# Swin block, two dynamic convolutions, Swin block: edge tiles earlier, upper conv features in the first block's drain, weight folds in the conv layers

### Which function is being tuned?

```python
def swin(x):                       # layer 0: windows of 8, shift 4; layer 3: windows of 7, shift 3
    xn = roll(ln(x) * g + b, (-shift, -shift))
    q, k, v = window_partition(xn) @ qkv_w + qkv_b         # 6 heads of 16
    attn = softmax(q * scale @ k.T + rel_bias + mask)      # mask differs from 0 in edge windows only
    x1 = x + roll(window_merge((attn @ v) @ proj_w + proj_b), (shift, shift))
    return x1 + gelu((ln(x1) * g2 + b2) @ w1 + b1) @ w2 + bias2

def dyn_conv(x):                   # layers 1 and 2
    pf0 = relu(x @ W1.T + b1)
    pf = pf0 @ W2.T + b2
    mask = softmax(pf @ mask_token.T, over all pixels)     # 8 masks
    mwf = (mask.sum(0) * pf).sum(over pixels)
    conv_w = (mwf @ Wh.T + bh).reshape(32, 32, 3, 3)       # one filter set per image
    xp = quick_gelu(x @ Wd.T + bd)
    return quick_gelu(conv3x3(xp, conv_w)) @ Wu.T + bu + x

x = swin(x); x = dyn_conv(x); x = dyn_conv(x); x = swin(x)   # x: 16 x 56 x 56 x 96
```

### Which lines change?

The first block's order of windows becomes 20 inner, 13 edge, 16 inner, so quad 6 and quad 8 hold windows of more than one kind, and the image's upper half is complete after quad 8. The relu and gelu features of the upper halves of both images (convolution layer 0) are computed in steps 13 to 15 of the first block; the relu tile gets a buffer of its own and the tile after the convolution borrows one. In steps 13 and 14 VectorE normalises before it makes the final sum. The warming matmuls of steps 14 and 15 go; the block matrices move from step 13 to step 15; the two folds of the last block's weights move to the layers, between pooled features and filters. The shift DMAs of a half now wait for that half alone. The functions left out of the diff pass these calls on or are empty for the last block.

```diff
@@ -34,13 +34,16 @@
-    def __init__(self, window, shift):
+    def __init__(self, window, shift, inner_first=None):
         self.window, self.shift = window, shift
...
         self.quads = -(-self.windows // TILES)
-        self.order = sorted(range(self.windows), key=self.kind_of_window)
+        by_kind = sorted(range(self.windows), key=self.kind_of_window)
+        inner = [w for w in by_kind if self.kind_of_window(w) == 0]
+        edge = [w for w in by_kind if self.kind_of_window(w) > 0]
+        self.order = inner[:inner_first] + edge + inner[len(inner[:inner_first]):]
@@ -308,6 +311,7 @@
     EARLY = 2
+    UPPER_PLACED = 9
     FULL = N == SLOT
@@ -429,6 +433,8 @@
             pe.wait_ge(x_cut, j + 1)
+            if j == 0:
+                pe.wait_ge(weights.folded, 3)
             if 0 < j < 4:
@@ -581,10 +587,17 @@
                 key(k + 1)
                 value(k + 1)
+            if k == QUADS + 1 and to_image:
+                take_y(k - 3)
+                later.front_on_pe(pe, banks[4], 0)
             if earlier:
                 mlp_out(k - 2)
-            if placed and to_image and k > QUADS:
+            if k == QUADS + 1 and to_image:
+                later.relu_on_pe(pe, banks[6], 1)
+            if k == QUADS + 2 and to_image:
                 take_y(k - 3)
+                later.front_on_pe(pe, banks[1], 1)
+                later.blocks_on_pe(pe, banks[0])
             if here:
                 attend(k, 0)
@@ -600,6 +613,9 @@
             if prev:
                 xn2_transposed(k - 1)
+            if k == QUADS and to_image:
+                pe.wait_ge(y_placed, UPPER_PLACED)
+                later.relu_on_pe(pe, banks[6], 0)
             if k == -1:
                 if from_image:
@@ -623,10 +639,6 @@
                 later.order_rel(pe, banks[6])
-            if k == QUADS:
-                later.fold_on_pe(pe, [banks[2], banks[3], banks[4]])
-            if k > QUADS and to_image:
-                keep_warm(2, banks[1])
@@ -702,6 +714,9 @@
             if prev:
                 xn2_t_copy(k - 1)
+            if k == QUADS:
+                later.relu_on_act(act, banks[6], 0)
+            if prev:
                 gelu(k - 1, 0)
             if here:
@@ -711,6 +726,10 @@
             if prev:
                 gelu(k - 1, 2)
+            if k == QUADS:
+                later.front_on_act(act, banks[4], 0)
+                later.relu_on_act(act, banks[6], 1)
+                later.front_on_act(act, banks[1], 1)
             if after:
                 exp(k + 1, 0)
@@ -952,10 +971,12 @@
             if after:
                 v_copy(k + 1)
-            if earlier:
+            if earlier and k < QUADS:
                 finish(k - 2)
             if prev:
                 normalise2(k - 1)
+            if earlier and k >= QUADS:
+                finish(k - 2)
             if ahead and from_image:
                 copy_x(k + 3)
@@ -969,8 +990,8 @@
                 later.add_masks(dve, banks[6])
-            if k == QUADS:
-                later.fold_on_dve(dve, [banks[2], banks[3], banks[4]])
+            if k == QUADS + 2:
+                later.blocks_on_dve(dve, banks[0])
             if k == QUADS - 2:
@@ -1111,14 +1132,69 @@
             .to_broadcast([P, LAYERS, GROUP, MASKS]),
-            self.unit_columns[:, :].unsqueeze(1).unsqueeze(3).to_broadcast([P, LAYERS, GROUP, MASKS]), ALU.mult)
+            self.unit_columns[:, :].unsqueeze(1).unsqueeze(3).to_broadcast([P, LAYERS, GROUP, MASKS]), ALU.mult
+            ).then_inc(self.columns_copied, 1)
+
+
+class Features:
+
+
+    def __init__(self, nc, ctx, image, weights):
+        def sem(label):
+            return nc.alloc_semaphore(f"conv_{label}")
+
+        self.image, self.weights = image, weights
+        self.relu = ctx.enter_context(nc.sbuf_tensor("conv_relu", [P, IMAGES, HALVES, UNIT], F32))
+        self.relu_in, self.relu_done = sem("relu_in"), sem("relu_done")
+        self.front_in, self.front_done = sem("front_in"), sem("front_done")
+
+    def order(self, n):
+
+        if n == 0:
+            return [(b, h) for h in range(HALVES) for b in range(IMAGES)]
+        return [(b, h) for b in range(IMAGES) for h in range(HALVES)]
+
+    def use_of(self, n, b, h):
+        return IMAGES * HALVES * n + self.order(n).index((b, h))
+
+    def half_on_pe(self, pe, bank, n, b, h, kind):
+        for c in range(GROUP):
+            first = UNIT_ROWS * (GROUP * h + c)
+            last = pe.matmul(bank[c * DOWN:(c + 1) * DOWN, 0:UNIT], self.weights.w_front[:, n, kind, :],
+                             self.image[0:C, b, first:first + UNIT_ROWS, 0:SIDE], start=True, stop=True)
+        return last
+
+    def relu_on_pe(self, pe, bank, n, b, h):
+        use = self.use_of(n, b, h)
+        if use == 0:
+            pe.wait_ge(self.weights.loaded, DMA * len(self.weights.parts))
+        else:
+            pe.wait_ge(self.relu_done, use)
+        self.half_on_pe(pe, bank, n, b, h, 1).then_inc(self.relu_in, 1)
+
+    def front_on_pe(self, pe, bank, n, b, h):
+        use = self.use_of(n, b, h)
+        if use > 0:
+            pe.wait_ge(self.front_done, use)
+        self.half_on_pe(pe, bank, n, b, h, 0).then_inc(self.front_in, 1)
+
+    def relu_on_act(self, act, bank, n, b, h):
+        act.wait_ge(self.relu_in, self.use_of(n, b, h) + 1)
+        act.activation(self.relu[:, b, h, :], bank[:, 0:UNIT], ACT.Relu, bias=self.weights.b_front[:, n, 1:2]
+                       ).then_inc(self.relu_done, 1)
+
+    def front_on_act(self, act, bank, n, b, h):
+        act.wait_ge(self.front_in, self.use_of(n, b, h) + 1)
+        act.activation(self.weights.front[:, b, h, :, 1:1 + SIDE],
+                       bank[:, 0:UNIT].rearrange("p (y x) -> p y x", y=UNIT_ROWS),
+                       ACT.Gelu_apprx_sigmoid, bias=self.weights.b_front[:, n, 0:1]).then_inc(self.front_done, 1)
...
-    def __init__(self, conv, last, consts):
-        self.conv, self.last, self.consts = conv, last, consts
+    def __init__(self, conv, last, consts, features):
+        self.conv, self.last, self.consts, self.features = conv, last, consts, features
...
@@ -1245,7 +1341,7 @@
     w_conv = borrow(IMAGES, OUTPUTS)[0:OUTPUTS].rearrange("p (b o) -> p b o", b=IMAGES)
-    relu = borrow(IMAGES, HALVES, UNIT).rearrange("p (b h u) -> p b h u", b=IMAGES, h=HALVES)
+    relu, relu_done, front_done = features.relu, features.relu_done, features.front_done
     row_max = sb("row_max", [P, 1])
...
@@ -1332,26 +1422,16 @@
     def _(pe):
-        def front_half(out, n, b, h, kind):
-            for c in range(GROUP):
-                first = UNIT_ROWS * (GROUP * h + c)
-                last = pe.matmul(out[group(c), 0:UNIT], w_front[:, n, kind, :],
-                                 image[0:C, b, first:first + UNIT_ROWS, 0:SIDE], start=True, stop=True)
-            return last
-
-        def features(n, b, h):
-            use = half_of(n, b, h)
+        def both(n, b, h):
             if n > 0:
                 pe.wait_ge(up_added, ADDS * (n - 1) + UNITS * b + GROUP * (h + 1))
-            if use > 0:
-                pe.wait_ge(relu_done, use)
-            front_half(relu_ps, n, b, h, 1).then_inc(relu_in, 1)
-            if use > 0:
-                pe.wait_ge(front_done, use)
-            front_half(front_ps, n, b, h, 0).then_inc(front_in, 1)
+            features.relu_on_pe(pe, relu_ps, n, b, h)
+            features.front_on_pe(pe, front_ps, n, b, h)
...
             pe.wait_ge(relu_done, IMAGES * HALVES * (n + 1))
+            if n == 0:
+                pe.wait_ge(weights.columns_copied, 2)
             for b in range(IMAGES):
@@ -1446,6 +1526,10 @@
             pool_features(n)
+            if n == 0:
+                last.fold_beta2(pe, relu_ps)
+            else:
+                last.fold_beta1(pe, relu_ps)
             hyper(n)
@@ -1457,37 +1541,32 @@
             if n + 1 < LAYERS:
-                features(n + 1, 0, 0)
-                features(n + 1, 0, 1)
+                pe.wait_ge(last.folded, 2)
+                both(n + 1, 0, 0)
+                both(n + 1, 0, 1)
                 up(pe, n, *fourth)
-                features(n + 1, 1, 0)
-                features(n + 1, 1, 1)
+                both(n + 1, 1, 0)
+                both(n + 1, 1, 1)
                 logits(n + 1)
...
         for b in range(IMAGES):
-            for h in range(HALVES):
-                features(0, b, h)
+            features.relu_on_pe(pe, relu_ps, 0, b, 1)
+            features.front_on_pe(pe, front_ps, 0, b, 1)
         logits(0)
...
     def _(act):
-        def features(n, b, h):
-            use = half_of(n, b, h)
-            act.wait_ge(relu_in, use + 1)
+        def both(n, b, h):
             if n > 0:
                 act.wait_ge(pooled_done, n)
-            act.activation(relu[:, b, h, :], relu_ps[:, 0:UNIT], ACT.Relu, bias=b_front[:, n, 1:2]
-                           ).then_inc(relu_done, 1)
-            act.wait_ge(front_in, use + 1)
```

(60 more changed lines are left out.)

### What does the profiler show before the change?

How to read it: one execution, slowest core, us unless ns; L and a number is a source line. 1 busy time by engine, 2 the same in 40 slices (tenths; PEclk the granted TensorE clock), 3 DMA queues, 4 the chain that set the end, 5 groups by cost and what they waited for, 6 DMA issues and landing times.

```text
span 499.3 us, 15680 instructions; the slowest of 8 cores (492.0 to 499.3 us)
## 1 busy us (share of the span) xinstructions
PE 462.6 (93%) x6459; PEld 325.5 (65%) x6459; DVE 355.0 (71%) x1253; ACT 311.7 (62%) x534; POOL 286.5 (57%) x413
## 2 busy tenths in 40 slices
PE   6789999999979998888988888999999999999995
PEld 4466677776657775634343456777777777777783
DVE  6878777788847885512543869888888888888761
ACT  1468777778755777162252045777777777778761
POOL 5558598666526542054085238877777777766431
PEclk9999999999997999997999779999999999999998
DMA  6415600000000000034061000000000000000000
GB/s 133 128 14 135 121 5 3 3 2 1 3 1 3 3 3 0 2 86 118 1 154 51 0 3 3 13 14 15 15 14 13 15 15 14 13 15 15 15 13 24
DMA packets 15322, 14.93 MB, mean 30 GB/s; under 512 B 10160, under 2 KB 14036, under 8 KB 14932
## 3 DMA queue, kind: packets, MB, share of 16 engines
q1 hardware_dynamic: 11884, 11.08, 8.9%
q0 software_dynamic: 1536, 2.50, 2.0%
q10 hardware_dynamic: 1832, 0.37, 0.5%
HBM read 6.38 MB, written 2.41 MB: 18 GB/s over the span
## 4 chain that ended last, share of the span: by engine, by line
PE 83%; DVE 9%; POOL 3%; issue 2%; ACT 2%; DMA 1%; ACTq 0%; POOLq 0%; DVEq 0%
PE bank L558 14%; PE bank L568 11%; PE bank L420 9%; PE bank L505 7%; PE bank L515 7%; PE bank L492 5%; PE bank L480 5%; PE bank L463 4%; PE bank L470 4%; PE bank L534 4%; PE bank L1433 4%; PE bank L1338 1%; PE bank L635 1%; PE bank L1298 1%; DVE image L1307 1%
## 5 line engine op out<-in xcount | busy, mean ns | idle before, releaser
L743 POOL TENSOR_TENSOR first_prob<-first_prob,first_row_max 128x512 f32<-128x512 f32 (+1 forms) x39 | 38.6, 993 | 43.6 <-DVE first_row_max L895 43.4
L743 POOL TENSOR_TENSOR last_prob<-last_prob,last_row_max 128x392 f32<-128x392 f32 x48 | 40.6, 849 | 28.7 <-DVE last_row_max L895 28.7
L735 POOL TENSOR_TENSOR last_rstd<-last_moments,minus_half 98x8 f32<-98x8 f32 (+1 forms) x19 | 27.7, 1457 | 39.1 <-DVE last_moments L841 39.1
L558 PE MATMUL bank<-last_xn_t,last_w 128*128 128x392 f32 x96 | 42.5, 534 | 1.2 <-ACT last_xn_t L646 1.2
L1536 POOL DMA_DIRECT2D conv_down<-conv_front x48 | 23.7, 503 | 33.7 <-ACT conv_front L1488 33.5
L735 POOL TENSOR_TENSOR first_rstd<-first_moments,minus_half 128x8 f32<-128x8 f32 (+2 forms) x17 | 22.2, 1308 | 34.2 <-DVE first_moments L841 34.2
L766 POOL TENSOR_SCALAR last_xn<-last_x_all,last_moments,last_rstd 98x96 f32<-98x96 f32 x56 | 39.8, 718 | 1.5
L558 PE MATMUL bank<-first_xn_t,first_w 128*128 128x512 f32 (+1 forms) x78 | 38.6, 586 | 1.3 <-ACT first_xn_t L646 1.3
L568 PE MATMUL bank<-last_w,last_hid_t 128*98 128x96 f32 x384 | 36.9, 253 | 0.0
L646 ACT ACTIVATE last_prob_t<-bank 128x392 f32<-128x392 f32 x48 | 23.1, 505 | 21.1 <-PE bank L505 20.9
L568 PEld LDWEIGHTS bank<-last_w,last_hid_t 128*98 128x98 f32 x384 | 34.6, 167 | 2.0 <-issue 0.5
(11 more groups left out here) (219 smaller groups left out, 1204.6 us busy)
## 6 DMA issues: line engine op xcount, KB each, us to landing
conv_down<-conv_front SPq DMA_DIRECT2D x48, 50.8 KB, 2.4
conv_down<-conv_front POOLq DMA_DIRECT2D x48, 50.8 KB, 2.1
conv_w_hyper<-L_Wh SPq DMA_DIRECT2D x2, 1188.0 KB, 11.9
y<-last_y SPq DMA_DIRECT2D x16, 147.0 KB
first_x_all<-x SPq DMA_DIRECT2D x1, 1392.0 KB, 8.6
first_x_all<-x SPq DMA_DIRECT2D x1, 768.0 KB, 7.2
first_w<-L_w ACTq DMA_DIRECT2D x2, 144.0 KB
last_w<-L_w SPq DMA_DIRECT2D x2, 144.0 KB
```

The costliest lines, as they stand in the source:

```text
L558: pe.matmul(by_token(h_bank[i], n), w1[:, i * P:(i + 1) * P], xn2_t[:, 0:n, :, :], start=True, stop=True).then_inc(h_done, 1)
L735: last = pool.tensor_tensor(rstd[:, norms, 0:n], moments[:, 5, norms, 0:n], minus_half[0:TOKENS, norms, 0:n], ALU.pow)
L743: pool.tensor_tensor(logits, logits, row_max[:, s, 0:2 * n].unsqueeze(2).to_broadcast([P, 2 * n, N]), ALU.subtract).then_inc(sub_done, 1)
```

### How fast was the old version?

| | |
|---|---|
| measured, median of 3 | 499.57 us (498.61 to 501.84) |
| profiled execution | 501.41 us, span of the slowest core 499.3 us |
| spans of the cores | 495.6, 499.3, 493.0, 494.1, 495.2, 492.7, 492.0, 498.8 us |
| their mean granted TensorE clocks | 0.978, 0.969, 0.983, 0.983, 0.976, 0.979, 0.986, 0.969 |
| busy, slowest core | TensorE 93%, VectorE 71%, ScalarE 62%, GpSimd 57% |
| chain that ended last | TensorE 83%, VectorE 9%, GpSimd 3%, issue 2%, ScalarE 2%, DMA 1% |
| first block, drain, convolutions | up to 196, 196 to 212.5, 212.5 to about 281 us |

### What was expected?

TensorE bounds most of the first block; at its end hand-overs between TensorE, VectorE and ScalarE form the chain. Terms -0.9 - 3.8 + 0.5 = -4.2 us give 495.3 us, range 491.5 to 498.7.

### What happened to the run time?

New time over old: 0.9862, so faster.

The changed kernel takes 492.37 us (median of 4, 491.87 to 493.60), the kernel before beside it 499.09 us; the ratio is 0.9862, 95% interval 0.9824 to 0.990. The profiled execution took 491.95 us. Its cores span 486.4 to 489.9 us at mean clocks of 0.982 to 0.986, where they spanned 492.0 to 499.3 us at 0.969 to 0.986.

What follows compares the result with a forecast made beforehand.

Steps and rivals of the forecast that it cites:

- within 1%: Whole kernel: time within 1% of the kernel before, chance 0.58; slower by over 1% had 0.04.
- faster: Whole kernel: faster than the kernel before by over 1%, chance 0.38.
- The features' stretch: First layer, feature matmuls to logits: four groups remain of eight, table load falls in the drain, about 3.8 us go.
- The layer's start: End of first block: folds and norm leave the path, one relu group joins it; net 0.9 us gained.
- one relu group: Drain: one upper relu group, 0.84 us, now stands between the last transposed norm and the hidden matmuls.
- the other three groups: Drain: the other upper feature groups fill gaps and replace the warming matmuls, so no time is counted for them.
- The norm ahead of the final sum: Drain, VectorE: normalising before the final sum takes that sum, about 0.6 us, off the path.
- The window order: First block: edge tiles move copies and mixed-mask additions to steps with VectorE about 80% busy, TensorE 100%; counted as nothing.
- The strongest way to slower: Mask step: mixed quad 8 adds about 3 us; another stall 6 us; with a second low-clock convolution stretch, about 504 us.
- The folds' return: Layers: the two weight folds come back there, half hidden behind VectorE's mask weights, costing 0.5 us.
- The clock: Slowest core, first convolutions: a denser drain may spare a clock fall or only shift it, 2 to 3 us either way.

### Why the prediction came out inside its range and still below its centre

**The main cause** is the shorter path from the first block's last projection to the first layer's logits: 13.46 or 13.47 us on all eight cores, where it was 19.00. With 0.25 us gained ahead of it and 0.57 us of folds given back behind it, the kernel lost 5.2 us at full clock (granted clock 1.00, 2.4 GHz), of 6.7 measured. The forecast was -4.2 us of work, 495.3 us in time; measured were 492.37 us, 1.4% less than before, where "within 1%" had been held likelier (0.58) than faster (0.38).

**The features' stretch: right, slightly small.** Forecast was 7.45 us falling to 3.6, a gain of 3.8; it fell from 7.34 to 3.16, a gain of 4.2. The four groups follow each other at 0.8 us, not 0.9, with no table load between them. The relu activation ran between two gelus of the MLP with no load of its own, as the Trainium skill, "ScalarE: Activation LUTs", section "Table sets: the hidden batching unit", says of cheap functions, which are in every set; the trace agrees, with one load of 1.28 us for the gelu approximation, from 204.70 to 205.98 us, while TensorE worked.

**The layer's start: near by size, but not by its terms.** Forecast was a net 0.9 us sooner: folds 1.14 and norm 0.6 off the path, one relu group of 0.84 us on it, the other three groups in gaps and in place of the warming matmuls (matmuls whose result nobody reads). It came 1.35 us sooner (10.31 us behind the last projection, from 11.66).
- The folds were not worth their whole 1.14 us: with them alone put back into the drain of the changed kernel, the path grew by 0.69 us.
- The block matrices were left out of the sum. With them and the folds both put back, in the kernel that has the upper features in the layer, the start came 1.6 us later.
- The norm ahead of the final sum is worth 0.96 us, not 0.6: with it put back behind the sum (and the upper features in the layer), the start went from 8.07 to 9.03 us behind the projection. The sum waited 0.57 us for the MLP's last matmuls, and the norm had waited with it.
- The upper feature groups delay the start by 2.24 us (8.07 to 10.31 us), more than the single group counted. The warming matmuls that they replace had cost 1.42 us (8.07 to 9.49 us with them back). So beyond the one group counted the other three cost 1.40 us, and counting that exchange as nothing was right. The upper groups pay all the same: they take 4.17 us out of the layer, net 1.93.

The nearness of 0.9 and 1.35 is partly luck, since the terms missed on both sides. Nor do the parts add up: with the 0.26 us of the window order they make 2.0 us, so 0.65 us of them overlap.

**The window order: counted as nothing, gave 0.5 us.** Alone on the kernel before it shortened the stretch from projection 9 to projection 12 by 0.25 us and the drain by 0.26 us, with a time ratio of 0.9983 (0.9947 to 1.0018). The strongest way to slower was that a quad of mixed windows, sharing a step with the mask additions, adds a stall of about 3 us and a stretch of low clock to it. It did not occur: that step took 19.4 to 20.8 us before the change and 19.1 to 19.7 after.

**The folds' return: right.** 0.5 us was forecast, 0.28 and 0.29 us were measured in the two layers.

**The clock: left open, and in part shown.** The prediction took the clock as 2 to 3 us either way and gave the warming matmuls no part in it. They had one. With the upper features back in the layer and no warming matmuls, the path was 1.93 us longer at full clock, yet 6 of 8 cores were granted a mean of about 0.6 of full speed around their feature matmuls and lost another 1.7 to 2.2 us; the time was 495.66 us. With the warming matmuls put back as well, no core fell to the lower level of 1.2 GHz there, at 1.42 us more on the chain, and the time was 496.31 us, no better. So the upper feature groups do two things in the drain: work that the layer no longer has to do, and TensorE work that holds the clock at its upper level of 2.4 GHz. Over all profiles, with either kind of work in the drain none of 48 cores fell between the last projection and the logits, and with neither 18 of 24 did. Two kernels with neither, and with the norm late or the folds and blocks in the drain, took 500.0 and 501.6 us in one run each, beside one run of 496.4 us of the kernel before, whose medians were 499.1 to 500.5 us otherwise.

The same holds further on. In the profile before, 4 of 8 cores were granted the lower level around the first layer's filters and convolutions, and 48 convolution matmuls took 6.22 to 6.33 us on three of them instead of 4.16. In the profile after, none was. It is the folds' place that goes with this, and not the denser drain: the changed kernel with nothing but the folds moved back into its drain had 4 cores fall there again and 2 more some 30 us later. Over four profiles with the folds in the layers none of 32 cores fell between 222 and 271 us; over four with them in the drain 16 of 32 did. Filling TensorE's gaps there on the kernel before removed the falls too, but one core then fell 30 us later and the time ratio was 0.9965 (0.9928 to 1.0002). The Trainium skill, "TensorE: Matmul & The Clock Gate", section "What's actually happening", says that a hardware monitor sets the clock by how busy the engine has been recently; these runs agree, since added matmuls with no use for the result kept it up (from 208 to 216 us a mean of 1.00 on all eight cores, against 0.57 to 0.71 on six without them).

**What stays open.** About 1.5 of the 6.7 us are not in the full-clock stages. They fit the falls that the slowest core no longer has: on core 1, slowest in both profiles, the stages from the logits to the last block became 3.5 us shorter though they hold two folds more. But each kernel has one profile of eight cores, and no run isolates that share.

### What carries over to other kernels?

Where a stage drains through short dependent steps, look for independent work of the next stage that needs only part of the output, and order the output so that this part is complete first. Compare full-clock cores stage by stage before a part of a change is called cheap or dear: the same removal cost 1.93 us of work on every core and as much again in clock on six of eight. Replace warming matmuls by real work; kept without it they cost 1.42 us here, dropped without it 1.7 to 2.2 us on most cores, and the kernel's time was about the same either way. Spread small independent matmuls over the places where TensorE would wait, as with the folds.

### What did the runs show of the hardware?

A chain that is shorter at full clock can be longer in time. The kernel without warming matmuls and upper features and with the norm late had 16.36 us from the last projection to the logits on three cores, against 19.00 before the change, and took 500.0 us in its one run; on two cores it took 19.47 us and on three 20.9 us, in the same execution of the same program, so one core's trace can't price what a clock costs. On a fallen core seven groups of feature matmuls ran back to back in 9.57 us, 1.37 us each, where on a full-clock core a group's piece of the chain took 0.84 to 0.92 us with ScalarE's 0.60 us between two pieces: ScalarE left the chain because TensorE was slow, not because ScalarE was fast.
